# State-space phase with its input products on TensorE, and layers with TensorE's loop over eight turns and copies on ScalarE

**Profiler page.** One profiled execution on the slowest core, in us unless ns is written; L12 is line 12 of the kernel. 1 busy time (PEld: TensorE's weight loads), 2 busy tenths in 40 slices (PEclk: granted clock), 3 DMA queues, 4 the chain that ended last, 5 costly groups with the idle time before them and its releaser, 6 DMA issues. The chain is left out here.

```text
span 4412.2 us, 128749 instructions
## 1 busy us (share of the span) xinstructions
PE 3758.5 (85%) x50656; PEld 2377.7 (54%) x50848; DVE 3458.9 (78%) x4380; ACT 2555.3 (58%) x3985; POOL 2227.9 (50%) x2155
## 2 busy tenths in 40 slices
PE   3777777768989999999899999989899989999896
PEld 1222222246666666666666666656566666666664
DVE  5999999957777877777787778777777778777774
ACT  2444444336666666666666666666666666666663
POOL 1444344445555555555555555555555555555552
PEclk7777777789999999999999999999999999999998
DMA  1000000044444444444444444444444444444443
GB/s 34 3 3 3 3 3 3 3 110 104 108 98 103 122 110 106 96 101 110 111 102 100 101 115 116 102 104 97 118 106 101 96 101 105 118 104 101 105 99 91
DMA packets 122713, 376.62 MB, mean 85 GB/s; under 512 B 35272, under 2 KB 41040, under 8 KB 112816
## 3 DMA queue, kind: packets, MB, share of 16 engines
q1 hardware_dynamic: 122224, 368.87, 34.2%
HBM read 50.11 MB, written 4.19 MB: 12 GB/s over the span
## 5 line engine op out<-in xcount | busy, mean ns | idle before, releaser
L1228 POOL TENSOR_TENSOR pr<-pr,qinv 128x512 f32<-128x512 f32 x384 | 422.5, 1121 | 1355.3 <-DVE pr L1335 1355.3
L889 PE MATMUL ring<-xin,wqk 128*128 128x256 f32 x3072 | 742.6, 388 | 89.0 <-issue 52.1
L889 PEld LDWEIGHTS ring<-xin,wqk 128*128 128x128 f32 x3072 | 579.4, 192 | 314.5 <-issue 152.6
L1070 ACT ACTIVATE sqs<-ring 128x512 f32<-128x512 f32 x768 | 441.9, 594 | 277.8 <-PE ring L889 275.7
L303 PE MATMUL ps_y<-hc,m_ident 128*128 128x512 f32 x512 | 389.7, 904 | 231.2 <-DVE hc L534 231.2
L1116 ACT COPY prt<-ps_p 64x1024 f32<-64x1024 f32 x384 | 386.7, 1007 | 320.9 <-PE ps_p L949 318.7
L1297 DVE SCALAR_TENSOR_TENSOR sines<-ring,parq,tabs 128x512 f32<-128x512 f32 x768 | 569.4, 741 | 0.0
L1342 DVE TENSOR_REDUCE ssum<-pr 128x16 f32<-128x1024 f32 x192 | 234.0, 1219 | 389.6 <-ACT pr L1099 388.1
L1218 POOL TENSOR_TENSOR qr<-qr,moved 128x512 f32<-128x512 f32 x384 | 497.7, 1317 | 4.6 <-DMA moved<-sines 4.6
L1218 POOL TENSOR_TENSOR kr<-kr,moved 128x512 f32<-128x512 f32 x384 | 483.1, 1279 | 3.1 <-DMA moved<-sines 3.1
L447 POOL TENSOR_TENSOR dBu<-dtx,bsp 128x1024 f32<-128x1024 f32 x128 | 326.6, 2552 | 288.5 <-ACT bsp L388 164.8
(11 more groups left out here) (130 smaller groups left out, 6374.1 us busy)
## 6 DMA issues: line engine op xcount, KB each, us to landing
moved<-sines SPq DMA_DIRECT2D x1536, 128.0 KB, 2.3
vals<-vals SPq DMA_DIRECT2D x96, 768.0 KB
tabs<-in_tables SPq DMA_DIRECT2D x49, 512.0 KB, 3.5
vals<-vals SPq DMA_DIRECT2D x96, 128.0 KB
vals<-vhalo SPq DMA_DIRECT2D x96, 128.0 KB
vhalo<-vals SPq DMA_DIRECT2D x95, 128.0 KB, 2.9
wqk<-in_wqk SPq DMA_DIRECT2D x12, 512.0 KB, 4.5
wv<-in_wv SPq DMA_DIRECT2D x6, 512.0 KB, 5.4
```

Of the source, the lines that this page charges most:

```text
L889: last = nc.tensor.matmul(ps_of(job)[:, TILE * c:TILE * (c + 1)], wqk[:, kq, 4 * o + 2 * g + c, :], xin[:, b, :], start=True, stop=True)
L1070: nc.scalar.activation(sqs[:, kq, 2 * g:2 * g + 2, :], ps_of(job), ACT.Square).then_inc(squared, 1)
L1228: nc.gpsimd.tensor_tensor(v, v, factor.unsqueeze(2).broadcast_to([P, NWIN, 2 * WIN]), ALU.mult).then_inc(q_scaled, 1)
```

**Old kernel.**

- time, median of three: 4422.34 us (4421.08 to 4442.18)
- the profiled execution: 4414.02 us, span 4412.2 us
- busy share of the span: TensorE, VectorE, ScalarE, GpSimd: 85%, 78%, 58%, 50%
- mean granted clock of TensorE: 0.937
- 128 steps of the state-space phase: about 80 to 890 us of the span
- six layers: about 900 to 4390 us

**Task.**

```python
x, z = split(hidden @ in_proj_w.T + in_proj_b)            # 256 channels each
x = silu(conv(x) + conv_b)                                # four taps over time
dt_lr, Bm, Cm = split(x @ x_proj_w.T, [dt_rank, dt_rank + d_state])
dt = softplus(dt_lr @ dt_proj_w.T + dt_proj_b)
deltaA = exp(dt[..., None] * A)
deltaBu = (dt * x)[..., None] * Bm[:, :, None, :]         # the scan's input, 16 states
def step(h, inp):
    dA_t, dBu_t, C_t = inp
    h = dA_t * h + dBu_t
    return h, einsum('bdn,bn->bd', h, C_t)
y = (scan(step) + x * D_param) * silu(z)
return y @ out_proj_w.T + out_proj_b
```

**Patch.** In the state-space phase, B and dt*x are brought onto tokens as partitions once in a chunk: B by products with time blocks of x as the stationary operand, dt*x by eight transposes. In each step ScalarE scales the identity by a column of the turned B, four blocks of 128 x 128, and TensorE multiplies the turned dt*x by these diagonals, four products of 128 columns for each half. The scan reads the result from PSUM, one bank for each half. The spread of B, its copy and GpSimd's product go; GpSimd keeps the copy of the last states. The two last parts of the next chunk's step width stand one step earlier.

In the layers, the token shifts into xin and xf and the addition of the norm's bias are done by ScalarE instead of VectorE, and TensorE's loop runs over the layers with eight turns written out in its body, after a first layer written out.

```diff
-        bsp = sb("bsp", [P, 2, CH])
+        NBLK = CH // P
+        bt = sb("bt", [P, 2, NBLK, STATE])
+        dtxt = sb("dtxt", [P, 2, NBLK, H2 * P])
+        diag = sb("diag", [P, 2, NBLK, P])
         dA = sb("dA", [P, 2, H2, CH])
-        dBu = sb("dBu", [P, 2, H2, CH])
...
-        ps_b = [psum(f"ps_b{i}", [P, 512]) for i in range(2)]
+        ps_u = [psum(f"ps_u{h}", [P, 512]) for h in range(H2)]
...
+            def turn_b(c):
+
+                pe.wait_ge(px_free, c * 6 + 4)
+                for k in range(NBLK):
+                    for h in range(H2):
+                        last = nc.tensor.matmul(ps_a[:, 0, STATE * k:STATE * (k + 1)], xc[:, c % 2, h, P * k:P * (k + 1)],
+                                                w_x[:, h, DT_RANK:DT_RANK + STATE], start=(h == 0), stop=(h == H2 - 1))
+                last.then_inc(px_full, 1)
+
+            def turn_x(c):
+
+                pe.wait_ge(px_free, c * 6 + 5)
+                pe.wait_ge(dtx_ready, c + 1)
+                for k in range(NBLK):
+                    for h in range(H2):
+                        at = P * (H2 * (k % 2) + h)
+                        last = nc.tensor.transpose(ps_a[:, k // 2, at:at + P], dtx[:, c % 2, h, P * k:P * (k + 1)], ident[:])
+                last.then_inc(px_full, 1)
+
+            def inputs(u, h):
+
+                c, n = divmod(u, STATE)
+                if n == 0:
+                    pe.wait_ge(px_free, c * 6 + 6)
+                pe.wait_ge(diag_ready, u + 1)
+                wait_from(pe, (scanned_first, scanned)[h], u)
+                for k in range(NBLK):
+                    last = nc.tensor.matmul(ps_u[h][:, P * k:P * (k + 1)], dtxt[:, c % 2, k, P * h:P * (h + 1)], diag[:, u % 2, k, :],
+                                            start=True, stop=True)
+                last.then_inc(u_full[h], 1)
...
+            turn_b(0)
+            spread_c(0)
+            spread_c(1)
+            turn_x(0)
+            inputs(0, 0)
+            inputs(0, 1)
             for u in range(STEPS):
                 c, n = divmod(u, STATE)
-                if u + 2 < STEPS:
-                    spread_b(u + 2)
+                if u + 1 < STEPS:
+                    inputs(u + 1, 0)
+                    inputs(u + 1, 1)
                 add(u)
...
+                    if n == 10:
+                        turn_b(c + 1)
+                    if n == 12:
+                        turn_x(c + 1)
...
-            def take_b(u):
-                act.wait_ge(b_full, u + 1)
-                wait_from(act, dbu_ready, u - 1)
-                nc.scalar.copy(bsp[:, u % 2, :], ps_b[u % 2][:]).then_inc(b_copied, 1)
+            def take_b(c):
+                act.wait_ge(px_full, c * 6 + 5)
+                wait_from(act, diag_ready, (c - 1) * STATE)
+                nc.scalar.copy(bt[:, c % 2].rearrange("p k n -> p (k n)"), ps_a[:, 0, 0:NBLK * STATE]).then_inc(px_free, 1)
+
+            def take_turned_x(c):
+                act.wait_ge(px_full, c * 6 + 6)
+                wait_from(act, u_full[0], (c - 1) * STATE)
+                wait_from(act, u_full[1], (c - 1) * STATE)
+                nc.scalar.copy(dtxt[:, c % 2].rearrange("p k d -> p (k d)"), ps_a[:].rearrange("p b t -> p (b t)")).then_inc(px_free, 1)
+
+            def spread_b(u):
+
+                c, n = divmod(u, STATE)
+                if n == 0:
+                    act.wait_ge(px_free, c * 6 + 5)
+                wait_from(act, u_full[0], u - 1)
+                wait_from(act, u_full[1], u - 1)
+                for k in range(NBLK):
+                    last = nc.scalar.activation(diag[:, u % 2, k, :], ident[:], ACT.Copy, scale=bt[:, c % 2, k, n:n + 1])
+                last.then_inc(diag_ready, 1)
...
-                take_b(u)
+                spread_b(u)
                 decay(u)
...
             for u in range(STEPS):
-                c, n = divmod(u, STATE)
-                if n == 0:
-                    pool.wait_ge(dtx_ready, c + 1)
-                pool.wait_ge(b_copied, u + 1)
-                wait_from(pool, scanned, u - 1)
-                nc.gpsimd.tensor_tensor(dBu[:, u % 2], dtx[:, c % 2], bsp[:, u % 2, :].unsqueeze(1).broadcast_to([P, H2, CH]),
-                                        ALU.mult).then_inc(dbu_ready, 1)
-                if u > 0:
-                    keep_state(u - 1)
+                keep_state(u)
...
                 for h in range(H2):
-                    i = nc.vector.tensor_tensor_scan(hs[:, u % 2, h, :], dA[:, u % 2, h, :], dBu[:, u % 2, h, :],
-                                                     state[:, n, h:h + 1], ALU.mult, ALU.add)
-                i.then_inc(scanned, 1)
+                    dve.wait_ge(u_full[h], u + 1)
+                    nc.vector.tensor_tensor_scan(hs[:, u % 2, h, :], dA[:, u % 2, h, :], ps_u[h][:], state[:, n, h:h + 1],
+                                                 ALU.mult, ALU.add).then_inc((scanned_first, scanned)[h], 1)
...
-            for it in range(AHEAD + 2):
+            for it in range(NT):
                 body(it)
-            with pe.Fori((AHEAD + 2) // 2, TURNS // 2) as two:
-                body(two * 2)
-                body(two * 2 + 1)
+            with pe.Fori(1, DEPTH) as l:
+                for i in range(NT):
+                    body(l * NT + i)
...
+            def shift_in(it, b):
+
+
+                i = it % NT
+                for lower in range(2):
+                    r = slice(64 * lower, 64 * lower + 64)
+                    col = b * ROW + PAD - lower + i * TILE
+                    nc.scalar.copy(xin[r, b, :], xt[r, bass.ds(col, TILE)]).then_inc(xin_ready, 1)
+
+            def shift_x1(t):
+                wait_taken(act, t, ("wo0", None))
+                wait_taken(act, t, ("wo1", None))
+                for lower in range(2):
+                    r = slice(64 * lower, 64 * lower + 64)
+                    nc.scalar.copy(xf[r], x1[r, :, 1 - lower:1 - lower + TILE]).then_inc(xf_shifted, 1)
+
+            def move_normed(t):
+
+                act.wait_ge(xn_scaled, t + 1)
+                nc.scalar.activation(xn[:], xsq[:], ACT.Identity, bias=par[:, LB:LB + 1]).then_inc(xn_ready, 1)
...
-                                               in1=rstd[:], op0=ALU.mult, op1=ALU.mult).then_inc(ff_dve, 1)
-                dve.wait_ge(ff_dve, t * 4 + 3)
-                nc.vector.tensor_scalar(xn[:], xsq[:], par[:, LB:LB + 1], None, ALU.add).then_inc(ff_dve, 1)
```

More of the change, by code:

```diff
@@ L219, in phase_mamba @@
         dtx_ready = sem("dtx_ready")
-        b_full, c_full = sem("b_full"), sem("c_full")
-        b_copied = sem("b_copied")
-        da_ready, dbu_ready = sem("da_ready"), sem("dbu_ready")
+        c_full = sem("c_full")
+        diag_ready = sem("diag_ready")
+        da_ready = sem("da_ready")
+        u_full = [sem(f"u{h}_full") for h in range(H2)]
+        scanned_first = sem("scanned_first")
         scanned = sem("scanned")
@@ L257, in input_half @@
                 if use == 0:
-                    wait_from(pe, px_free, c * 4)
+                    wait_from(pe, px_free, c * 6)
                     wait_from(pe, so_ready, c - 1)
                 else:
-                    pe.wait_ge(px_free, c * 4 + 1)
+                    pe.wait_ge(px_free, c * 6 + 1)
                 for h in range(H2):
@@ L267, in project_x @@
             def project_x(c):
-                pe.wait_ge(px_free, c * 4 + 2)
+                pe.wait_ge(px_free, c * 6 + 2)
                 pe.wait_ge(xc_ready, c + 1)
@@ L278, in project_dt @@
             def project_dt(c):
-                pe.wait_ge(px_free, c * 4 + 3)
+                pe.wait_ge(px_free, c * 6 + 3)
                 pe.wait_ge(bc_ready, c + 1)
@@ L283, in project_dt, with spread_c @@
                 last.then_inc(px_full, 1)
-            def spread_b(u):
+            def turn_b(c):
[23 more added lines that the diff above has]
+                last.then_inc(u_full[h], 1)
+            def spread_c(u):
                 c, n = divmod(u, STATE)
@@ L288, in spread_b @@
                     pe.wait_ge(bc_ready, c + 1)
-                wait_from(pe, b_copied, u - 1)
-                nc.tensor.matmul(ps_b[u % 2][:], pick[:, n, :], bc[:, c % 2, :], start=True, stop=True).then_inc(b_full, 1)
-            def spread_c(u):
-                c, n = divmod(u, STATE)
                 wait_from(pe, hc_ready, u - 1)
@@ L307, in output @@
             def output(c):
-                pe.wait_ge(px_free, 4 * min(c + 2, CHUNKS))
+                pe.wait_ge(px_free, 6 * min(c + 2, CHUNKS))
                 pe.wait_ge(y_step, c * 2 + 2)
@@ L320, in _ @@
             project_dt(0)
-            for u in range(2):
-                spread_b(u)
-                spread_c(u)
+            turn_b(0)
[4 more added lines that the diff above has]
+            inputs(0, 1)
             for u in range(STEPS):
                 c, n = divmod(u, STATE)
-                if u + 2 < STEPS:
-                    spread_b(u + 2)
+                if u + 1 < STEPS:
+                    inputs(u + 1, 0)
```

(55 more changed lines are left out.)

**Effect.** The edit saved 4.5% of the run time.

The changed kernel took 4230.79 us (median of 4 runs, 4224.62 to 4236.30) against 4425.15 us before: ratio 0.9553, with a 95% interval of 0.9525 to 0.9582; the medians lie 194 us apart. The profiled execution took 4230.56 us, its span is 4228.1 us, 184 us less than the profiled one before; TensorE's mean granted clock rose from 0.937 to 0.979.

The account below looks back on a forecast made before the run. VectorE set the state-space pace, with TensorE expected to become its limit; TensorE limited the layers. From 4422 us, 120 for the state-space phase, 40 for the loop and 15 for copies came off: about 4247 us, range 4140 to 4350.

Parts of the forecast that it names:

- 120 us from the state-space phase: State-space phase: 128 steps at 5.4 us each, 690 us in all instead of some 810, so 120 us less.
- 40 from TensorE's loop over eight turns: Layers: 52 us of issue idle before the first projection, read as 21 jumps; four remain, so about 40 us go.
- 15 from the copies moved to ScalarE: Layers: copies moved to ScalarE shorten some VectorE waits, 15 us less.
- the product's absence: State-space scans: without GpSimd's product a scan averages 1.225 us instead of 1.73, so 256 scans give back about 129 us.
- The other VectorE operations: State-space phase: convolution and step-width operations overlapping GpSimd's product give back perhaps 60 us more, an estimate.
- TensorE as the new limit: State-space phase: TensorE gains work, 16 product records per step, and becomes the limit; VectorE alone would allow about 620 us.
- 4.1 us on a step without projections: State-space step on TensorE: products 1.9 us, addition 1.9, spread of C 0.3, together 4.1 us.
- 5.4 for a mean step: State-space step: 4.1 us, near 0.8 more for projections, and waits between engines, taken as 5.4 us.
- TensorE at the full clock: State-space phase: the forecast needs TensorE's full clock, which a saturated TensorE should get; it was 0.74 before.
- strongest opposite: State-space phase: TensorE stays at the lower level, 7.9 us a step plus projections, about 250 us more, near 4620; slower 0.09.

**Why the prediction came true, and which of its reasons did.**

The prediction said 4247 us, faster; measured were 4230.79, in its range. Its sum was 120 us from the state-space phase, 40 from TensorE's loop over eight turns and 15 from the copies moved to ScalarE; the traces show 111 us for the first and 73 for the two changes in the layers together.

**The main cause.** In the state-space phase VectorE set the pace, and its scans read both streams, decay and input, from SBUF while GpSimd multiplied there. A pair of scans took 4.42 us beside such a product and 2.45 without one. In the changed kernel the product is gone and the input comes from PSUM; the scan's mean is 1.27 us instead of 1.73, or 119 us less VectorE time. The prediction credited the product's absence, and the traces bear it out: in the kernel before, 148 of the 256 scans met no product and took 1.26 us, 108 met one and took 2.37. What it did not name is that the place of the input would have been enough by itself. That was shown by a pair of runs with GpSimd made to multiply beside the scans again: with the input in PSUM the scan took 1.27 us, with the same input copied to SBUF 1.78 us on the mean. So either of the two frees the scans, and no run tells what each gave in the changed kernel, which has both. A sign of it stood in the trace before: the weighing, which reads C from PSUM, took 1.22 us in every step, with a product beside it or not. The size was forecast at 129 us; the difference to 119 comes from setting half of a pair's 2.45 us, in which the two records overlap, against a mean of single records, 1.73, where the busy time gives 432.5/256 = 1.69. The Trainium skill, page "SBUF — State Buffer", section "SBUF: two separate sides", states that VectorE and GpSimd share a pair of ports as an exclusive lock, which a VectorE operation needs in a two-port mode or when it has "two SBUF inputs (only against a GpSimd op that reads SBUF)". By that rule an input in PSUM takes the scan out of the contest, and the runs agree: 2.45 us for a pair beside the product from PSUM, 4.28 from SBUF.

**The other VectorE operations.** The prediction put perhaps 60 us on them, without a row behind it, so the good match is in part luck. Five groups (the convolution, two operations of the softplus, the sum that gives the step width, the gate) fell by 22.1 + 14.2 + 13.0 + 8.7 + 6.4 = 64 us. For these GpSimd's silence is the cause: with a product of its own back beside the scans, and the scans unhurt, the convolution's step took 1.02 us instead of 0.75, the softplus operations 2.80 instead of 1.23 and 1.41 instead of 0.68, and the kernel 4282 us instead of 4231; with the product beside the weighing, the step width took 2.12 instead of 1.22, the gate 1.79 instead of 1.22, and the kernel 4260 us. Which operation grows depends on which the product meets: dt*x, at 1.23 us before and after the change, took 2.80 in the first of these runs.

**What was given back.** VectorE thus lost 183 us of busy time, and the phase only 111. The scans' wait for their input rose from 9 to 63 us, now a wait for TensorE, which carries the products, and VectorE's wait for ScalarE's copy of B and C from 18 to 32. The prediction foresaw TensorE as the new limit. It put 4.1 us on a step without projections and 5.4 for a mean step; the trace shows 4.13 and 681.5/127.5 = 5.35 us (from the first scan to the last). It needed TensorE at the full clock, and in the middle of the phase the granted clock rose from 0.74 to 0.98, with an addition of 1.88 us instead of 3.48. Its strongest opposite, TensorE staying at the lower level, was added up wrongly: 7.9 us and at least 0.8 for the projections make 128 x 8.7 = 1114 us, some 300 above the 810 before and not 250, so near 4670 us and not 4620.

**TensorE as the limit** is shown only for the plain steps of 4.13 us, 26 of the 127 between the first scan and the last; 23 others take VectorE's own 3.6 to 3.8 us already. With the products in one record instead of two, such a step fell from 4.13 to 3.62 us, yet the kernel gained only 9 us, and 4 of them from the first scan to the last: the plain steps gave 13 us and the others took 9 back. The granted clock fell from 0.98 to 0.87 in the middle of the phase, an addition record grew from 612 to 754 ns, and VectorE kept 55 us of waits for products. How much of these waits is the clock's and how much the order of TensorE's jobs is open.

**The layers.** TensorE's busy time is the same before and after (3155 and 3160 us); its idle time fell by 78 us. With the loop alone changed the kernel gained 23 us (interval of the ratio 0.9927 to 0.9966), with the copies alone 34 us (0.9905 to 0.9943). The prediction's terms were 40 and 15, so as single changes both were mis-sized. The loop: the wait ahead of the first projection came 21 times, once for each jump back, 2.5 us each, and fell from 52 to 11 us with four jumps. All issue waits fell by 42 us, near the forecast; but the five largest kinds of waits for VectorE grew by 17, presumably since TensorE reached VectorE's results sooner. The Trainium skill, page "Runtime: NRT & Kernel Launch", section "Instruction fetch mechanics", says that a taken branch whose target lies outside the fetched pages waits for a fetch; the 21 waits for 21 jumps agree with it, though no run here shows the fetch itself. The copies: the prediction named "some VectorE waits" without reading them. The largest, before the products of v, was 53 us, 47 waits, one in nearly each turn; with the copies moved it fell to 12. That row was in the trace. The five kinds of waits fell from 118 to 77 us, and the issue waits took 22 of it back, which leaves 19 us in the profiled execution, near the forecast; that the median gained 34 is not explained by these rows.

**The sum.** The two parts of the layers give 57 us by their medians when each is alone; together they give 73 by the profiled pair. The intervals of the two (15 to 32, and 25 to 42 us) do not quite exclude that they simply add. But from the first projection to the end, one profiled execution each, the loop alone saved 20 us, the copies alone 23 and both 73, so together they seem to save more than apart. The rows say how: alone, each change gave 17 to 22 us back to the other kind of wait, while with both the issue waits are lower by 43 us and the waits for the other engines' results by 31. That reading is argued from the rows, not tested. The total was right partly by luck, because a state-space term that was 9 us too large and layers' terms that were 18 too small met.

**What to carry to other kernels.**

Where VectorE is the limit and an operation's time has two modes in the trace (here 2.45 and 4.42 us for the same pair), look at what GpSimd does beside the long one, and at where the inputs lie: either silence on GpSimd or one input in PSUM can be enough, as both were for the scan here, and the second works even if GpSimd stays busy. Sum what the slowed engine loses and then read which wait takes its place; here 183 us of busy time became 111 us of phase. For a bottleneck engine list its idle time by releaser, and expect that removing one kind of wait feeds another: 42 us of issue waits were worth 23 us alone. Changes that remove both kinds may be worth more together than each by itself.

**What the runs showed of the hardware that was not expected.**

- A scan with one stream from PSUM is as fast as one with both in SBUF undisturbed (1.27 and 1.26 us) and is not slowed at all by GpSimd's product beside it; the product also kept its length (2.12 us, against 3.04 beside a scan from SBUF).
- With cheaper products TensorE's granted clock was lower, 0.87 instead of 0.98 in the same stretch of the phase, and most of the saving of the plain steps did not reach the end. One run shows this; that the clock alone took the saving is not shown.
